# Order of TensorE's work within a pair of attention strips: all products first, then all masks

### What is the reference?

```python
scores = jnp.einsum('bhqd,bhkd->bhqk', q, k) / jnp.sqrt(jnp.float32(f))
scores = scores + alibi[None]
scores = jnp.where(causal == 0, -1000000000.0, scores)
weights = jax.nn.softmax(scores, axis=-1)
attn = jnp.einsum('bhqk,bhkd->bhqd', weights, v).transpose(0, 2, 1, 3)
...
```

### What was edited?

Products of a pair's slot together, then its masks.

In each slot TensorE now does the products of the scores of pair p+3 first, then the ring's products (maxima, turning, projection), then the masks of the ring's banks, then the masks of the scores, then the weighing. At the pairs in `PARTED`, which hold a block's end, the first strip of the weighing still stands ahead of all that. A bank or pair without a mask is signalled behind its last product; one with a mask behind its last mask. Since banks can then be signalled out of their order, maxima banks have two semaphores, one for those without and one for those with masks, and VectorE waits on the one that belongs to the bank. The work ahead of the first slot keeps its order.

```diff
+MAX_MASKED = [any(g[4] for g in segments) for segments in MAXES]
+MASKED = [any(g[0] >= TPB * STRIPS[j][0] for j in (2 * p, 2 * p + 1) for g in STRIPS[j][1]) for p in range(NPAIR)]
...
-        s_mm = sem("max_bank_scored")
+        s_mm = [sem("max_bank_scored"), sem("max_bank_masked")]
...
                 m = RING[k][1]
-                wait(dve, s_mm, g.count(NM, m + 1))
+                masked = MAX_MASKED[m]
+                wait(dve, s_mm[masked], g.count(MAX_MASKED.count(masked), MAX_MASKED[:m + 1].count(masked)))
...
-            def max_bank(g, k):
+            def max_products(g, k):
...
+                if not MAX_MASKED[m]:
+                    mm.then_inc(s_mm[0], 1)
+
+            def max_masks(k):
+                m = RING[k][1]
                 for qt, k0, w, col, diagonal in MAXES[m]:
                     if diagonal:
                         mm = pe.matmul(ring(k)[:, col + w - P:col + w], eye16[:], maskq[:], start=False, stop=True,
                                        skip_group_check=True)
-                mm.then_inc(s_mm, 1)
+                if MAX_MASKED[m]:
+                    mm.then_inc(s_mm[1], 1)
+
+            def max_bank(g, k):
+                max_products(g, k)
+                max_masks(k)
...
-            def score(h, p):
+            def score_products(h, p, signal=True):
...
+                if signal and not MASKED[p]:
+                    mm.then_inc(s_sc, 1)
+
+            def score_masks(p, signals=1):
                 for j in (2 * p, 2 * p + 1):
                     bank = psA[:, 2 * (p % 2) + j % 2, :]
                     for kt, q0, w, col in STRIPS[j][1]:
                         if kt >= TPB * STRIPS[j][0]:
                             mm = pe.matmul(bank[:, col:col + P], eye16[:], maskk[:], start=False, stop=True,
                                            skip_group_check=True)
-                mm.then_inc(s_sc, 1)
+                if MASKED[p]:
+                    mm.then_inc(s_sc, signals)
+
+            def score(h, p):
+                score_products(h, p)
+                score_masks(p)
...
             def slot(h, attend, maximum, placing, projecting):
                 for p in range(NPAIR):
                     if attend and PARTED[p]:
                         weigh(h, 2 * p)
-                    for k in RING_AT[p] if index(h) or p >= AHEAD else ():
-                        kind, n = RING[k]
-                        if kind == "max" and maximum:
-                            ring_free(h, k, projecting, placing and index(h) > 0)
-                            max_bank(h.plus(1), k)
...
-                    if attend:
-                        if p + SCORE_LEAD < NPAIR:
-                            score(h, p + SCORE_LEAD)
-                        elif maximum:
-                            score(h.plus(1), p + SCORE_LEAD - NPAIR)
-                        if not PARTED[p]:
-                            weigh(h, 2 * p)
-                        weigh(h, 2 * p + 1)
...
+                    ahead = p + SCORE_LEAD
+                    scored = h if ahead < NPAIR else h.plus(1)
+                    if ahead < NPAIR or maximum:
+                        score_products(scored, ahead % NPAIR)
+                    ring_products(h, p, maximum, placing, projecting)
+                    if not maximum:
+                        output_products(p)
+                    if maximum and (index(h) or p >= AHEAD):
+                        for k in RING_AT[p]:
+                            if RING[k][0] == "max":
+                                max_masks(k)
+                    if ahead < NPAIR or maximum:
+                        score_masks(ahead % NPAIR)
+                    if not PARTED[p]:
+                        weigh(h, 2 * p)
+                    weigh(h, 2 * p + 1)
```

More of the change, by code:

```diff
@@ L1166, in max_bank @@
                     wait(pe, s_kx[g.par], g.turns(KX))
-                first = True
-                for qt, k0, w, col, diagonal in MAXES[m]:
+                for n, (qt, k0, w, col, diagonal) in enumerate(MAXES[m]):
                     mm = pe.matmul(ring(k)[:, col:col + w], Qx[0:KA, g.par, qt * P:(qt + 1) * P],
-                                   Kx[0:KA, g.par, k0:k0 + w], start=first, stop=True, skip_group_check=True)
-                    first = False
+                                   Kx[0:KA, g.par, k0:k0 + w], start=(n == 0), stop=True, skip_group_check=True)
+                if not MAX_MASKED[m]:
+                    mm.then_inc(s_mm[0], 1)
+            def max_masks(k):
+                m = RING[k][1]
                 for qt, k0, w, col, diagonal in MAXES[m]:
@@ L1229, in weigh, with ring_products, output_products @@
                 mm.then_inc(s_pv, 1)
+            def ring_products(h, p, maximum, placing, projecting):
+                for k in RING_AT[p] if index(h) or p >= AHEAD else ():
+                    kind, n = RING[k]
+                    if kind == "max" and maximum:
+                        ring_free(h, k, projecting, placing and index(h) > 0)
+                        max_products(h.plus(1), k)
+                    elif kind == "turn" and maximum:
+                        ring_free(h, k, projecting, placing and index(h) > 0)
+                        turn_maxima(h.plus(1), k)
+                    elif kind == "proj" and projecting:
+                        ring_free(h, k, projecting, placing and index(h) > 0)
+                        project(h.plus(3), n, ring(k))
+            def output_products(p):
+                if p == OUTPUT_AT[0]:
+                    pe.wait_ge(s_neg, ALL["neg"])
+                    pe.wait_ge(s_ld_wo, 16)
+                    pe.wait_ge(s_ld, 16 * len(late_loads))
+                    for c in range(8):
+                        mm = pe.matmul(ring(0)[0:1, 0:D], bvc[:, c:c + 1], wo_f[:, c * D:(c + 1) * D],
+                                       start=(c == 0), stop=(c == 7))
+                    mm.then_inc(s_bvo, 1)
+                if p == OUTPUT_AT[2]:
+                    pe.wait_ge(s_brow, 2)
+                    pe.matmul(ring(1)[:, 0:D], ones[0:1, :], brow[:, 1, :], start=True, stop=True).then_inc(s_bias, 1)
             def slot(h, attend, maximum, placing, projecting):
@@ L1255, in slot @@
-                    if not maximum and p == OUTPUT_AT[2]:
-                        pe.wait_ge(s_brow, 2)
-                        pe.matmul(ring(1)[:, 0:D], ones[0:1, :], brow[:, 1, :], start=True, stop=True).then_inc(s_bias, 1)
-                    if attend:
-                        if p + SCORE_LEAD < NPAIR:
-                            score(h, p + SCORE_LEAD)
-                        elif maximum:
-                            score(h.plus(1), p + SCORE_LEAD - NPAIR)
-                        if not PARTED[p]:
-                            weigh(h, 2 * p)
-                        weigh(h, 2 * p + 1)
@@ L1266, in slot @@
-                if maximum and not attend:
-                    for p in range(SCORE_LEAD):
-                        score(h.plus(1), p)
+                    ahead = p + SCORE_LEAD
[5 more added lines that the diff above has]
+                        output_products(p)
```

### Where does the old version spend its time?

One profiled execution on the slowest core, in us unless ns is written; L12 is line 12 of the kernel. 1 busy time (PEld: TensorE's weight loads), 2 busy tenths in 40 slices (PEclk: granted clock), 3 DMA queues, 4 the chain that ended last, 5 costly groups with the idle time before them and its releaser, 6 DMA issues.

```text
span 1064.5 us, 26710 instructions
## 1 busy us (share of the span) xinstructions
PE 1007.2 (95%) x10372; PEld 793.5 (75%) x10372; DVE 915.8 (86%) x1547; ACT 791.6 (74%) x992; POOL 741.6 (70%) x620
## 2 busy tenths in 40 slices
PE   4688999999999999999999999999999988999997
PEld 2455777887778787777887778787887856878776
DVE  7877799999999999999999999997757667888887
ACT  4474877778787877877778787877788677888885
POOL 3366889989899998989989899997778682000000
PEclk9896999999999999999999999998999999999999
DMA  8387343716435362553715445362730554023100
GB/s 219 116 276 163 78 118 59 155 41 126 93 74 144 49 139 67 100 121 55 154 40 127 103 64 137 57 136 61 202 122 20 219 88 73 13 77 59 31 11 10
DMA packets 141072, 106.37 MB, mean 100 GB/s; under 512 B 112361, under 2 KB 116978, under 8 KB 140178
## 3 DMA queue, kind: packets, MB, share of 16 engines
q1 hardware_dynamic: 140946, 104.67, 42.5%
HBM read 36.28 MB, written 17.89 MB: 51 GB/s over the span
## 4 chain that ended last, share of the span: by engine, by line
PE 47%; POOL 27%; issue 15%; DVE 7%; ACT 2%; DMA 1%; POOLq 0%; SPq 0%; DVEq 0%; ACTq 0%
POOL prob_lo L480 22%; PE psB L1169 8%; PE psA L1193 5%; PE psA L1196 5%; POOL qk L1013 3%; PE psB L1223 3%; PE psB L1225 3%; PE psA L1403 3%; PE psB L1227 3%; PE psB L1419 3%; PE psB L1421 2%; PE psA L1405 2%; PE psA L1404 2%; PE psB L1420 2%; DVE mxp L613 2%
## 5 line engine op out<-in xcount | busy, mean ns | idle before, releaser
L480 POOL TENSOR_TENSOR prob_lo<-prob,prob_hi 128x512 f16<-128x512 f32 x468 | 552.5, 1205 | 67.4 <-ACT prob L878 63.6
L877 ACT ACTIVATE prob_hi<-psA 128x1024 f16<-128x1024 f32 (+1 forms) x288 | 281.9, 979 | 156.7 <-PE psA L1196 84.2
L613 DVE TENSOR_REDUCE mxp<-psB 128x1 f32<-128x512 f32 (+3 forms) x640 | 347.7, 600 | 22.6 <-PE psB L1174 11.2
L878 ACT ACTIVATE prob<-psA 128x1024 f32<-128x1024 f32 (+1 forms) x288 | 280.7, 975 | 0.0
L1193 PE MATMUL psA<-Qx,Kx 69*128 69x512 f32 (+3 forms) x640 | 241.6, 382 | 3.0 <-ACT prob L878 2.2
L1223 PEld LDWEIGHTS psB<-v,prob_hi 128*128 128x128 f16 x2176 | 201.1, 96 | 57.6 <-issue 27.5
L1223 PE MATMUL psB<-v,prob_hi 128*128 128x65 f16 x2176 | 235.9, 194 | 8.2 <-POOL prob_lo L480 6.5
L1225 PE MATMUL psB<-v,prob_hi 128*128 128x64 f16 x2176 | 234.8, 196 | 0.0
L1227 PE MATMUL psB<-v,prob_lo 128*128 128x65 f16 x2176 | 233.1, 192 | 0.0
L1196 PE MATMUL psA<-Ql,Kl 128*128 128x512 f32 (+3 forms) x640 | 230.6, 371 | 0.0
L1169 PE MATMUL psB<-Kx,Qx 68*128 68x512 f32 (+3 forms) x640 | 207.5, 414 | 4.9 <-DVE mxp L613 3.4
(11 more groups left out here) (186 smaller groups left out, 1440.8 us busy)
## 6 DMA issues: line engine op xcount, KB each, us to landing
Kl<-qk_parts SPq DMA_DIRECT2D x128, 128.0 KB, 3.0
Ql<-qk_parts SPq DMA_DIRECT2D x64, 192.0 KB, 3.3
Kx<-qk_parts SPq DMA_DIRECT2D x64, 128.0 KB
v<-v_scratch SPq DMA_DIRECT2D x32, 256.0 KB, 5.6
att_scratch<-att SPq DMA_DIRECT2D x14, 512.0 KB, 4.1
Qx<-qk_parts SPq DMA_DIRECT2D x32, 192.0 KB
v_scratch<-prob_hi SPq DMA_DIRECT2D x16, 256.0 KB, 2.5
v_scratch<-prob_lo SPq DMA_DIRECT2D x16, 256.0 KB, 2.7
```

The lines of the kernel that those rows point to most:

```text
L480: engine.tensor_tensor(strip(prob_lo, h, j), prob[:, j % (2 * NP), c0:c1], strip(prob_hi, h, j), ALU.subtract).then_inc(s_pl[low_by(h, j)], 1)
L613: red = dve.tensor_reduce(mxp[:, qt, k0 // TB:k0 // TB + 1], ring(k)[:, col:col + w], AX.X, ALU.max)
L877: act.activation(prob_hi[:, 2 * n:2 * n + 2, :].rearrange("p a b -> p (a b)")[:, c0:c1], scores, ACT.Exp)
L878: act.activation(prob[:, 2 * (p % NP):2 * (p % NP) + 2, :].rearrange("p a b -> p (a b)")[:, c0:c1], scores, ACT.Exp).then_inc(s_exp, 1)
```

### How fast was the old version?

| | |
|---|---|
| time, median of 3 runs | 1065.99 us (1065.67 to 1068.83) |
| the profiled execution's own time | 1066.27 us |
| its span | 1064.5 us |
| TensorE busy (PE) | 1007.2 us, 95% |
| VectorE busy (DVE) | 915.8 us, 86% |
| ScalarE busy (ACT) | 791.6 us, 74% |
| GpSimd busy (POOL) | 741.6 us, 70% |
| mean granted TensorE clock | 0.982 |

### What did the forecast say?

The prediction took TensorE to bound the attention heads: 148 returns x 0.08 = 12 us saved, a third of it lost, so 8 to 9 us gained. It gave 1057.5 us, between 1051 and 1067.

### Faster or slower?

The kernel now needs 3.7% more time.

The changed kernel takes 1106.89 us (median of 4 runs, 1104.29 to 1108.2) against 1066.34 us (median of 4): 1.0371 times the time of before, 95% interval 1.0351 to 1.0391. It is 40.6 us slower.

The account below looks back on a forecast made before the run.

Parts of the forecast that it names:

- TensorE sets the pace, busy 49.5 of 50 us; what its stream loses is first-hand time.: In the sixteen attention heads, TensorE's products start without gaps, so shortening its stream saves time directly; busy 49.5 of 50 us.
- 148 returns of 0.08 us, 12 us: In fifteen heads' maxima, 148 returns from bf16 masks to fp32 products go, each costing about 0.08 us: 12 us.
- anyway: At each slot's end, grouped masks stand ahead of the f16 weighing, which was said to follow masks already before the change.
- A masked bank is signalled up to 0.5 us later.: Counted against the gain: a masked bank is signalled only behind the other products of its pair, up to 0.5 us later.
- All maxima come 0.94 us later against the weighing; VectorE has 2.7 us of 50 free.: Counted against the gain: maxima follow two strips' products (0.94 us); VectorE, 2.7 us of 50 free, meets a shorter stream sooner.
- Scores ask for the exponentials of two pairs back, with the same two slots as before.: Scores, now earlier in the slot, need exponentials of two pairs back sooner, but these still have the same two slots.
- The way to the other side: Later maxima delay VectorE's low parts and normalisations, so the weighing waits; net 0.6 us in 16 heads, 1076 us; slower 0.14.

### Why was the prediction wrong?

**The main cause.** The change made the kernel 40.6 us slower (1106.89 against 1066.34 us) because, in slots 11 to 17 of each head (a slot is TensorE's work for one of the 18 pairs of strips), it puts what other engines wait for, the projections and the last banks of maxima with their masks, behind 0.94 us of score products. With only these seven slots put back to the old order (the ring's products, that is maxima, turning and projections, ahead of the scores, and each maxima bank followed by its own masks) and the changed order kept in slots 0 to 10, the kernel took 1067.3 us, 0.9995 times the kernel before, run beside it (0.9984 to 1.0007). The change has two halves, the order and the grouping of masks, and either alone gives nearly the full loss. "Ring first" below is the old order of products; the kernel before took 1067.7 to 1068.2 us (medians) beside the experiments:

| kernel | us |
|---|---|
| before, beside the changed one | 1066.3 |
| changed | 1106.9 |
| scores first in slots 11 to 17 only, each bank with its own masks | 1102.1 (one run) |
| scores first everywhere, each bank with its own masks | 1105.8 (one run) |
| ring first everywhere, masks grouped | 1111.4 |
| the same, own masks in slots 2, 3, 11 | 1086.5 |
| the same, own masks in slots 2, 3, 11, 12 | 1070.5 |
| changed, ring first in slots 11, 13, 14, 15, 17 | 1090.9 |
| the same, own mask in slot 11 | 1083.1 |
| changed in slots 0 to 10, as before from slot 11 on | 1067.3 |

The traces show two paths.

1. *Projection, rotation, sum, low part, weighing.* A projection behind the scores reaches VectorE's rotation later (VectorE idled 1.03 us for one), GpSimd's sum waits for the rotation (63.3 us between 250 and 750 us, where it was 11.6 us), and the low parts stand behind rotation and sum in both queues. The weighing, in TensorE's own queue, then waits for low parts: 0.96 us in slot 16.
2. *Last maxima banks, maximum, turning, next head's scores.* A mask that stands behind the products of its slot makes its bank late: with the ring first and masks grouped, VectorE idled 1.46 us for the single mask of slot 11, and TensorE stood idle for 1.56 us at the turning of slot 13. Giving the masks of slot 12 back to their banks took 16 us off by itself (1086.5 to 1070.5 us).

With the scores first in slots 11 to 17 and nothing grouped (1102.1 us) the trace shows the first path without the second: TensorE never waits at the turning between 250 and 750 us, but 14.7 us for low parts (5.3 us before) and 7.6 us for a rotation that frees a bank of the ring (none before). No run moved the projections by themselves, so what each of the products moved there costs is read from the waits only.

The two halves do not add up. Both delay VectorE's queue, which fits, but no run shows how they share the loss. In the changed kernel the turning stands behind the scores, 0.94 us later than with the ring first, and waited 0.5 us there, not 1.6.

By the Trainium skill, "TensorE: Matmul & The Clock Gate", section "Architectural detail: the array is 16× 32×32, not 1× 128×128", TensorE's queue can pull weight loads ahead of matmuls under way, while the queues of the other engines are strictly first in, first out. The trace of the changed kernel agrees for GpSimd: it idled 2.90 us for one rotation, took the sum at 537.10 us and the low part behind it at 538.34 us, although ScalarE's last exponential before that had ended at 536.44 us.

**The prediction, point by point.** It gave 1057.5 us, 8 to 9 us faster, with a range of 1051 to 1067.

*"TensorE sets the pace, busy 49.5 of 50 us; what its stream loses is first-hand time."* This is the step that failed. The busy share hid that TensorE is held at one point of each head, the turning (the transpose of the row maxima). In the kernel before, VectorE's timeline ends the maxima with the maximum over all, and TensorE's turning follows at once:

```profile
504.22 1.42 DVE L613 TENSOR_REDUCE mxp<-psB 128x1 f32<-128x384 f32 x4
505.67 0.22 DVE L618 TENSOR_REDUCE mx<-mxp 128x16 f32<-128x64 f32 x1
```

```profile
505.88 0.19 PE L1227 MATMUL psB<-v,prob_lo 128*128 128x65 f16 x1
506.04 0.27 PE L1180 MATMUL psB<-eye,mx 128*16 128x128 f32 x1
```

The turning starts 0.37 us after the maximum starts and 0.16 us after the last weighing product, where these start 0.03 us apart: that chain had no slack. With the ring first and all masks grouped, a wait of 1.46 us of VectorE for a late bank came out as 1.56 us of idle TensorE at the turning. A gain of TensorE ahead of this point would have to wait there for VectorE. With the changed order in slots 0 to 10 alone it is the same, VectorE's row and then TensorE's:

```profile
505.64 0.22 DVE L622 TENSOR_REDUCE mx<-mxp 128x16 f32<-128x64 f32 x1
```

```profile
506.01 0.27 PE L1192 MATMUL psB<-eye,mx 128*16 128x128 f32 x1
```

Again 0.37 us; the head took 45.56 us from turning to turning (460.45 to 506.01) against 45.61 (460.43 to 506.04). From slot 4 to this point VectorE's timeline there shows one idle time, 0.30 us. This fits that VectorE paces the maxima, which would be why the shorter stream brought nothing; no run with a faster VectorE tested it. The Trainium skill, "Perfetto Trace Analysis", section "Identifying the Most-Contended Engine", says that TensorE's busy percentage is not a good measure of how close a kernel is to its roofline, and gives pipelined instructions as the reason. Here, too, the share misled, by hiding waits: at 99% busy TensorE's weight loads for maxima banks had waited 14.1 us in 500 for VectorE's reductions.

*"148 returns of 0.08 us, 12 us"* (a return is an fp32 product behind a bf16 mask). The mechanism is there, its size was doubled. In slots 2, 3, 6 and 12, seven returns fewer shortened TensorE's stream by 0.29 us, 0.04 us each, so 6 us for 148. The 0.08 us was right for the start behind a mask, but the masks and products took more elsewhere: three masks together take 0.18 us (503.55 to 503.73), where the three stood 0.04 and 0.10 us ahead of the next fp32 product before. The weighing did not follow masks "anyway" either: in slots 2, 3 and 12 it had stood behind fp32 scores. With the changed order in slots 0 to 10 alone none of the gain reached the end (0.9995 of before).

*"A masked bank is signalled up to 0.5 us later."* Mis-sized. I counted the products of its kind; the projection of slot 11 stands in the same ring and in the ring-first kernel the scores as well, which makes 1.64 us, and VectorE idled 1.46 for the mask of slot 11. In the changed kernel the scores stand ahead of that bank, and VectorE idled 0.53 us for its mask. That this falls on the last banks ahead of the turning was not seen.

*"All maxima come 0.94 us later against the weighing; VectorE has 2.7 us of 50 free."* I took an average of free time for slack. In the kernel before, the free time of one head lay in slots 3 and 4 (idle 0.55 and 0.57 us) and in slots 14 and 15 (0.69 and 0.21 us), and in these last two VectorE already idled for the projections. From slot 5 to the maximum over all it had none. That the projections move as well was not followed at all.

*"Scores ask for the exponentials of two pairs back, with the same two slots as before."* True for pairs of one head. The first scores of the next head also wait for the row of maxima; in the changed kernel TensorE idles 0.45 us ahead of them, and they start 0.14 us after that row's DMA had landed (issued at 533.40, 2.5 us to landing, start at 536.04). The profile names no releaser for it, and no run took this wait alone.

*The way to the other side*, the prediction's case for a slower kernel, was that later maxima hold up low parts and normalisations in VectorE's queue, so that the weighing waits. That was part of the mechanism, priced at 0.6 us a head and a probability of 0.14; projections and turning, which it left out, belong to it, and the whole costs 2.7 to 3 us a head.

### What carries over to other kernels?

When several engines are above 90% busy, none of them is "the" bottleneck: before moving work in one queue, go through each thing that it hands over and look at how long after the hand-over its reader starts. Where a reader starts at once (here the turning, 0.37 us behind the start of the maximum), the producer must stay where it is or go earlier. Group work for the sake of a cheaper stream only where nobody waits for the first piece of the group, and signal a piece before filler work, not behind it.

### What did the runs show of the hardware?

In the rows looked at, at full clock, the next start behind a 512-column fp32 product comes after 0.23 us, but after 0.31 us where that product itself stood behind a bf16 mask (523.81 to 524.12 us before), and after 0.32 us behind the f16 weighing (502.05 to 502.37 us in the changed kernel). Grouping the bf16 products took only 0.04 us per avoided change off the stream (0.29 us for seven), half of that difference.
